# Moving the end of a mixture-of-experts stage into the attention stage that follows it

**Profile.** One profiled execution on the slowest core, in us unless ns is written; L12 is line 12 of the kernel. 1 busy time (PEld: TensorE's weight loads), 2 busy tenths in 40 slices (PEclk: granted clock), 3 DMA queues, 4 the chain that ended last, 5 costly groups with the idle time before them and its releaser, 6 DMA issues. The chain is left out here.

```text
span 1696.3 us, 30747 instructions
## 1 busy us (share of the span) xinstructions
PE 1483.6 (87%) x11059; PEld 1085.3 (64%) x11059; DVE 1009.1 (59%) x2372; ACT 854.9 (50%) x1876; POOL 672.6 (40%) x779
## 2 busy tenths in 40 slices
PE   4589999899887999996849999899998899879996
PEld 3256676566774677675737877877877467635554
DVE  6656647666476799994045554366645412546665
ACT  5455555655547877772524444544444323225552
POOL 3397715977133677872130000100003522123334
PEclk8789999999998899997959999999998899969998
DMA  7300000000204765616243000000000110200000
GB/s 217 98 14 14 13 14 1 14 13 19 89 1 62 87 73 81 80 41 139 74 126 93 1 1 1 1 2 1 1 1 1 35 48 20 62 4 2 2 2 26
DMA packets 80943, 66.58 MB, mean 39 GB/s; under 512 B 28283, under 2 KB 67242, under 8 KB 80814
## 3 DMA queue, kind: packets, MB, share of 16 engines
q1 hardware_dynamic: 71198, 57.24, 16.4%
q0 software_dynamic: 2688, 5.53, 1.1%
q10 hardware_dynamic: 6928, 2.12, 0.6%
HBM read 48.89 MB, written 11.71 MB: 36 GB/s over the span
## 5 line engine op out<-in xcount | busy, mean ns | idle before, releaser
L1557 POOL TENSOR_TENSOR inject<-delta_x,b_rows 128x512 f32<-128x512 f32 x128 | 160.2, 1277 | 65.1 <-DVE delta_x L1854 37.5
L1881 DVE TENSOR_TENSOR_SCAN state<-bank,inject 128x512 f32<-128x512 f32 x128 | 150.1, 1209 | 7.5 <-issue 5.2
L2314 POOL TENSOR_TENSOR ve<-mv,eps 128x1 f32<-128x1 f32 x32 | 6.1, 190 | 336.0 <-DVE mv L2462 336.0
L1786 ACT ACTIVATE bank<-delta,a_neg 128x255 f32<-128x255 f32 x256 | 108.9, 473 | 6.8 <-DVE state L1881 6.1
L2423 ACT ACTIVATE Z<-bank 128x512 f32<-128x512 f32 x64 | 34.7, 594 | 127.9 <-PE bank L2376 127.9
L2400 ACT ACTIVATE U<-bank 128x512 f32<-128x512 f32 x128 | 74.7, 593 | 41.1 <-PE bank L2337 40.1
L1661 PEld LDWEIGHTS bank<-tabs,by_token 128*128 128x128 f32 x512 | 68.7, 198 | 25.0 <-issue 15.1
L632 POOL TENSOR_TENSOR rotated<-rot_cos,rot_sin 128x512 f32<-128x512 f32 x52 | 65.8, 1269 | 46.0 <-DVE rot_sin L1001 46.0
L3613 DVE TENSOR_REDUCE top<-bank 128x2 f32<-128x512 f32 (+1 forms) x96 | 61.9, 686 | 35.6 <-PE bank L3317 17.8
L1797 ACT ACTIVATE by_token<-bank,c_cols 128x256 f32<-128x256 f32 x128 | 53.7, 470 | 50.5 <-PE bank L1635 50.2
L638 POOL TENSOR_TENSOR inv_norm<-sum_sq,neghalf 128x16 f32<-128x16 f32 x26 | 76.1, 2925 | 3.9 <-POOL sum_sq L636 0.8
(11 more groups left out here) (575 smaller groups left out, 4126.7 us busy)
## 6 DMA issues: line engine op xcount, KB each, us to landing
b_rows<-rows_dram SPq DMA_DIRECT2D x32, 512.0 KB, 9.0
v<-v SPq DMA_DIRECT2D x32, 130.0 KB, 2.3
by_token<-zero SPq DMA_DIRECT2D x8, 256.0 KB, 3.3
moe_w<-in_L_ffn_rg_dram SPq DMA_DIRECT2D x1, 2048.0 KB, 8.4
moe_w<-in_L_ffn_ru_dram SPq DMA_DIRECT2D x1, 2048.0 KB, 13.7
x_with_id<-by_token SPq DMA_DIRECT2D x16, 128.0 KB, 2.4
wqkv<-in_L_ffn_wqkv_dram SPq DMA_DIRECT2D x2, 768.0 KB
rows<-padded SPq DMA_DIRECT2D x5, 258.0 KB, 4.6
```

The costliest lines, as they stand in the source:

```text
L1557: pool.tensor_tensor(dB[:, n % R, :, :], dx[:, :, seq(n)], both(b_all[:, q % 4, n % CH, :]), ALU.mult).then_inc(s.inject.sem, 1)
L1786: last = act.activation(dA[n % RD][:, c, 1:L], delta[:, c, i * L + 1:(i + 1) * L], ACT.Exp, scale=a_neg[:, c, k:k + 1])
L1881: dve.tensor_tensor_scan(flat(h[:, n % R, :, :]), flat(dA[n % RD]), flat(dB[:, n % R, :, :]), 0.0, ALU.mult, ALU.add).then_inc(s.state.sem, 1)
```

**Timings so far.**

| what | value |
| --- | --- |
| time, median of 3 runs | 1695.76 us (1693.24 to 1698.86) |
| profiled execution | 1698.1 us, its span 1696.3 us |
| PE busy | 1483.6 us (87%) |
| PEld busy | 1085.3 us (64%) |
| DVE busy | 1009.1 us (59%) |
| ACT busy | 854.9 us (50%) |
| POOL busy | 672.6 us (40%) |
| mean granted TensorE clock | 0.939 of full speed |

**Task.**

```python
def _L1_ffn_ref(x, w_router, w_gate, w_up, w_down):
    ...
    slot = jnp.where(accepted, top1 * C + pos, E * C)
    buf = jnp.zeros((E * C + 1, H), dtype=x.dtype).at[slot].set(xt)
    buf = buf[:E * C].reshape(E, C, H)
    g = jnp.einsum('ech,ehf->ecf', buf, w_gate)
    u = jnp.einsum('ech,ehf->ecf', buf, w_up)
    y = jnp.einsum('ecf,efh->ech', jax.nn.silu(g) * u, w_down)
    out_tok = y.reshape(E * C, H)[jnp.clip(slot, 0, E * C - 1)]
    out_tok = jnp.where(accepted[:, None], out_tok * gate[:, None], 0.0)
    return (xt + out_tok).reshape(B, S, H)
...
x = _layernorm(x + _L1_ffn_ref(x, L1_ffn_w_router, L1_ffn_w_gate, L1_ffn_w_up, L1_ffn_w_down), axis=-1)
x = _layernorm(x + _L2_attn_ref(x, ...), axis=-1)   # first step: attention over groups of 32 tokens
```

**Modification.** The gathers, the combination with `x`, the norm, the transposes and the copies to `xT` leave the block of the experts and go into the block of the attentions, in four groups of four tiles. The first group (two batches) stands ahead of the first attention. The other three stand in the units of its first turn: VectorE combines group k+1 at the end of unit k and normalises it at the start of unit k+1, TensorE transposes it at the end of that unit, and ScalarE copies it. The reciprocal root is now a power on GpSimd, as in the attention, and no square root on ScalarE. The doubling of `x` moves into the expert steps. The gathered rows and the normalised ones take the room of tiles that the block's multilayer perceptron uses later, and SyncE waits for all gathers before it loads the weights of the layer after. The removed code of VectorE, ScalarE and TensorE is the one printed above and is left out here.

```diff
@@ stage_switch_experts: ScalarE
+                    if 2 <= j < 6:
+                        of = net.x_tok[:, (j - 2) * 512:(j - 1) * 512]
+                        act.activation(of, of, ACT.Copy, scale=2.0).then_inc(s.doubled.sem, 1)
                 copy_y(act, STEPS - 1)
-                for g in range(4):
-                    of = net.x_tok[:, g * 512:(g + 1) * 512]
-                    act.activation(of, of, ACT.Copy, scale=2.0).then_inc(s.doubled.sem, 1)
...
@@ stage_switch_experts: GpSimd
-                pool.wait_ge(stored, 16 * STEPS)
-                pool.wait_ge(s.slots.sem, s.slots.at(0, 2))
-                for t in range(NT):
-                    if t == RUN:
-                        for batch in range(t // TPB):
-                            pool.wait_ge(arrived[batch], 16 * TPB)
-                    pool.indirect_dma_start(yg[:, t, :], None, net.slots_out[0],
-                                            bass.IndirectOffsetOnAxis(ap=gather[:, t:t + 1], axis=0)).then_inc(arrived[t // TPB], 16)
...
@@ new functions, ahead of attention
+MOE_PAIRS = B // 2
+MOE_SPEC = f"index:1 combined:{NT} stats:{NT} agg:{MOE_PAIRS} var_eps:{MOE_PAIRS} rstd:{MOE_PAIRS} xn_ready:{MOE_PAIRS} xnT_ready:{MOE_PAIRS} x_updated:{MOE_PAIRS} "
+
+
+def gathered_rows(net, s, r, arrived):
+
+    PT = 2 * TPB
+    gate, places = gates_of(net)
+    tiles = lambda q: range(PT * q, PT * (q + 1))
+    st, mv, ve, rstd, yg, xn = r.st, r.mv, r.ve, r.rstd, r.yg, r.xn
+
+    def normed(pool, q):
+        of = slice(PT * q, PT * (q + 1))
+        pool.wait_ge(s.agg.sem, s.agg.at(0, q + 1))
+        pool.tensor_tensor(ve[:, of], mv[:, of, 1], net.eps[:, 0:PT], ALU.add).then_inc(s.var_eps.sem, 1)
+        pool.wait_ge(s.var_eps.sem, s.var_eps.at(0, q + 1))
+        pool.tensor_tensor(rstd[:, of], ve[:, of], net.neghalf[:, 0:PT], ALU.pow).then_inc(s.rstd.sem, 1)
+
+    def on_gpsimd(pool):
+        pool.tensor_copy(r.index[:, :], places).then_inc(s.index.sem, 1)
+        pool.wait_ge(net.stored, 16 * (E1 // 4))
+        pool.wait_ge(s.index.sem, s.index.at(0, 1))
+        for t in range(NT):
+            if t == RUN - TPB:
+                normed(pool, 0)
+            if t == RUN:
+                for batch in range(t // TPB):
+                    pool.wait_ge(arrived[batch], 16 * TPB)
+            pool.indirect_dma_start(yg[:, t, :], None, net.slots_out[0],
+                                    bass.IndirectOffsetOnAxis(ap=r.index[:, t:t + 1], axis=0)).then_inc(arrived[t // TPB], 16)
+        normed(pool, 1)
+
+    def combine(dve, q):
+        for t in tiles(q):
+            if t % TPB == 0:
+                dve.wait_ge(arrived[t // TPB], 16 * TPB)
+            dve.scalar_tensor_tensor(yg[:, t, :], yg[:, t, :], gate[:, t:t + 1], net.x_tok[:, t * P:(t + 1) * P], ALU.mult, ALU.add)\
+                .then_inc(s.combined.sem, 1)
+        for t in tiles(q):
+            dve.wait_ge(s.combined.sem, s.combined.at(0, t + 1))
+            dve.bn_stats(st[:, t, :], yg[:, t, :]).then_inc(s.stats.sem, 1)
+        for t in tiles(q):
+            dve.wait_ge(s.stats.sem, s.stats.at(0, t + 1))
+            last = dve.bn_aggr(mv[:, t, :], st[:, t, :])
+        last.then_inc(s.agg.sem, 1)
+
+    def normalise(dve, q):
+        dve.wait_ge(s.rstd.sem, s.rstd.at(0, q + 1))
+        dve.wait_ge(s.xnT_ready.sem, s.xnT_ready.at(0, q))
+        for t in tiles(q):
+            last = dve.tensor_scalar(xn[:, t % PT, :], yg[:, t, :], mv[:, t, 0:1], rstd[:, t:t + 1], ALU.subtract, ALU.mult)
+        last.then_inc(s.xn_ready.sem, 1)
+
+    def turn_rows(pe, q, to):
+        pe.wait_ge(s.xn_ready.sem, s.xn_ready.at(0, q + 1))
+        for t in range(PT):
+            last = pe.transpose(to[:, t * P:(t + 1) * P], xn[:, t, :], net.tab("ident"))
+        last.then_inc(s.xnT_ready.sem, 1)
+
+    def update(act, q, of):
+        act.wait_ge(s.xnT_ready.sem, s.xnT_ready.at(0, q + 1))
+        act.activation(net.xT[:, q * 2 * L:(q + 1) * 2 * L], of[:, :], ACT.Identity).then_inc(s.x_updated.sem, 1)
+
+    def updated(eng, q):
+        eng.wait_ge(s.x_updated.sem, s.x_updated.at(0, q + 1))
+
+    return group(normed=normed, on_gpsimd=on_gpsimd, combine=combine, normalise=normalise, turn_rows=turn_rows, update=update, updated=updated)
+
+
-def attention(net, s, b, w, mask, src, dst, w_res, pb_rows, bias_bank, ready):
+def attention(net, s, b, w, mask, src, dst, w_res, pb_rows, bias_bank, ready, moe=None):
...
@@ attention: GpSimd
+        for k in range(K):
+            unit(0, k)
+            if moe and k < K - 2:
+                moe.normed(pool, k + 2)
+        with pool.Fori(1, TURNS) as i:
...
@@ attention: TensorE, ScalarE, VectorE
+                    if moe and first and k >= 2:
+                        moe.updated(pe, k - 1)
                     project(i, k - 1)
...
                     pe.matmul(bank[4 + b][:, :], x_tok[blk, k % 2, :], A[blk, k % 2, :], start=True, stop=True).then_inc(s.z_ps.sem, 1)
+                if moe and first and k >= 1:
+                    pe.wait_ge(s.y_sum.sem, s.y_sum.at(0, k))
+                    moe.turn_rows(pe, k, bank[3])
+            if moe and first:
+                moe.updated(pe, K - 1)
...
+                if moe and first and k >= 1:
+                    moe.update(act, k, bank[3])
...
+                if moe and first and k >= 1:
+                    moe.normalise(dve, k)
...
+                if moe and first and k < K - 1:
+                    moe.combine(dve, k + 1)
...
@@ second_layer
+        arrived = [net.for_good.enter_context(nc.semaphore(net.name("rows_in"))) for _ in range(B)]
+        in_tiles = lambda ap: ap.rearrange("p (t d) -> p t d", d=D)
+        moe_rooms = group(index=ctx.enter_context(nc.sbuf_tensor(net.name("places"), [P, NT], I32)), **norms("moe")._asdict(),
+                          yg=in_tiles(relu_rooms.hid[:, :, :, :].rearrange("p k c t -> p (k c t)")),
+                          xn=in_tiles(relu_rooms.z[:, :, :].rearrange("p k t -> p (k t)")))
+        moe = gathered_rows(net, part(s, "moe_"), moe_rooms, arrived)
...
-                       lambda act, first, k: None)
+                       lambda act, first, k: moe.updated(act, k // K) if first else None, moe)
...
+                for batch in arrived:
+                    sp.wait_ge(batch, 16 * TPB)
...
+                moe.on_gpsimd(pool)
                 la.on_gpsimd(pool)
...
+                moe.turn_rows(pe, 0, bank[6])
                 la.begin_tensor(pe)
 
                 def biases_kept(pe):
                     for kept in (s_la.pb_rows, s_sa.pb_rows, s_lf.b2, s_pf.b2):
                         pe.wait_ge(kept.sem, kept.at(0, 1))
+                    moe.updated(pe, 0)
...
-                la.begin_scalar(act)
                 lf.keep_bias(act)
                 pf.keep_bias(act)
+                moe.update(act, 0, bank[6])
+                la.begin_scalar(act)
...
+                moe.combine(dve, 0)
+                moe.normalise(dve, 0)
                 la.on_vector(dve)
...
```

More of the change, by code:

```diff
@@ L76 @@
     pass
-OTHER_SIGNALS = 54
+OTHER_SIGNALS = 62
 def two_pools(nc, net):
@@ L1962, in counts_before, with gates_of @@
     link(dve.tensor_tensor(flat(pre), flat(pre), inside, ALU.add))
+def gates_of(net):
+    return net.w_in[:, 0:NT], net.w_in[:, NT:2 * NT]
 def stage_switch_experts(nc, net, io):
@@ L1973, in stage_switch_experts @@
         before, ones = (sb(k, [P, P], BF16) for k in ("before", "ones16"))
-        top, tot, inv, gate, index, acc, pos, slot, offset = (sb(k, [P, NT]) for k in (
-            "top", "total", "inv", "gate", "index", "accepted", "pos", "slot", "offset"))
-        scatter, gather = sb("scatter", [P, NT], I32), sb("gather", [P, NT], I32)
+        top, tot, inv, index, acc, pos, slot, offset = (sb(k, [P, NT]) for k in (
+            "top", "total", "inv", "index", "accepted", "pos", "slot", "offset"))
+        scatter = sb("scatter", [P, NT], I32)
+        gate, gather = gates_of(net)
         KT = SLOTS // P
@@ L1979, in stage_switch_experts @@
         act_g, hid = sb("act_g", [P, 2, 4 * C1]), sb("hid", [P, 2, 4 * C1])
-        y, yg = sb("y", [P, E1, D]), sb("y_token", [P, NT, D])
-        st, mv, root, rstd = sb("n_st", [P, NT, 6]), sb("n_mv", [P, NT, 2]), sb("n_root", [P, NT]), sb("n_rstd", [P, NT])
-        xn = sb("n_xn", [P, 2, TPB, D])
+        y = sb("y", [P, E1, D])
         STEPS = E1 // 4
@@ L1985, in stage_switch_experts @@
         s = open_stage(nc, net, f"v:80 tables:1 fold_ps:{2 * GROUPS} fold_sb:{2 * COPIES} w_res:2 shifted:1 exp:1 hot:1 counts:1 slots:2 rowsT_ps:5 rowsT:5 g_ps:{STEPS} u_ps:{STEPS} "
-                       f"silu:{STEPS} hid:{STEPS} y_ps:{STEPS} y_sb:{STEPS} doubled:4 combined:{NT} stats:{NT} agg:{B} root:{B} rstd:{B} "
-                       f"xn_ready:{B} xnT_ready:{B} x_updated:{B} "
+                       f"silu:{STEPS} hid:{STEPS} y_ps:{STEPS} y_sb:{STEPS} doubled:4 "
                        + in_parts("heads_in", 2, 64) + in_parts("parts_in", SLOTS // P // 4, 16))
```

(12 more changed lines are left out.)

**Outcome.** The kernel now needs 0.53% more time.

The changed kernel took 1705.47 us, median of 6 runs (1704.02 to 1706.2), beside 1695.49 us for the kernel before (6 runs): a ratio of 1.0053, 95% interval 1.0042 to 1.0064, so slower by some 9 us by the ratio (the two medians lie 10.0 us apart). Its profiled execution took 1706.2 us, with a span of 1704.4 us.

A forecast was written before the change was run, and what follows sets the result against it. No engine was taken as full where the change acts: a chain of gather, combination, norm and transpose bounds the front, TensorE the attention behind. The sum -16 + 15 + 2, about 1 us slower, gave 1696.5 us, range 1689 to 1703.

The forecast's parts named there:

- +2 for transposes and copies of the last group: End of the attention's first turn: the last group's transposes and copy cost about 2 us more.
- The front: Last expert copy to first attention scores: four tiles suffice instead of sixteen, so the attention begins earlier, 16 us gained.
- The length of VectorE's insert: Between two units of the first round: combination and statistics 2.45, power with sum 1.4, normalisation 1.1, some 5 us.
- they count in full: 15 us: Three first-round transitions: 5 us each delay maximum, exponential and the copies for which TensorE already waits, 15 us in all.
- the +1 of the forecast: Whole kernel: -16 + 15 + 2, about 1 us slower, the front's gain paid back in the first round.
- The rival named: First-round transitions: 2 us or more of insert hides behind TensorE, block ends without delay, 1688 us; chance of faster 0.24.

**Why the prediction was wrong.**

The forecast was 1696.5 us, range 1689 to 1703, from a sum of -16 in front, +15 for VectorE's work in three transitions and +2 for transposes and copies of the last group. The kernel took 1705.5 us, slower by 0.42 to 0.64%.

**The front: right.** The prediction let the attention begin 16 us earlier, because four tiles suffice and the other twelve come later. From the last expert copy to the first scores it was 25.66 us instead of 41.03, a gain of 15.4 us. One term in it was too small: the end of the block and the start of the next delay the first gather by 3.0 us (5.40 us after the last expert copy, 2.42 before), where 1.6 was assumed; the steps behind it were a little shorter than assumed and made up for part of that.

**The length of VectorE's insert: right.** The prediction put 5 us of combination, statistics, power and normalisation ahead of each maximum, and said that they delay TensorE in full because it already waits for ScalarE's copies behind the exponential. In the second unit VectorE's insert ran for 4.65 us, and TensorE waited 4.58 us for these copies, where it had waited nothing in this unit before and 0.18 us in later ones. (Normalising four tiles was put at 1.1 us, where twice the 0.62 us it was taken from makes 1.24; it took 1.11.) With VectorE's and GpSimd's part of the three groups left out, and all transposes and copies kept, the waits went and the first turn cost 2.2 us more than before instead of 22.6. These 2.2 us are the transposes, copies and waits, 1.7 of them behind the last group, where the prediction had put about 2.

**What failed: "they count in full: 15 us".** The step took the wait to be all that it costs, with TensorE's work behind it at its old pace. But the idle wait costs a second time. The granted clock fell in it and was 0.50 in the 5 us that followed in the second unit: eight matmuls took 2.08 us instead of 1.16, sixteen 3.50 instead of 1.95. With 26 useless transposes filling each wait, and nothing else altered but the place of one wait for a copy, the clock stayed at 1.00, these matmuls took 1.16 and 1.95 us, three units became 7.0 us shorter together, and the kernel took 1696.1 us (ratio 0.9993 to the kernel before). So the term was mis-sized: the three transitions and the last group cost 22.6 us and not 17. Of these, 7.0 us are lost clock, which the forecast put at nothing, 2.2 the transposes and copies, and the rest, 13.4 us, the waits themselves, where 15 was forecast. Without the lost clock these stages come to +0.2 us, beside the +1 of the forecast; that this lies so close is in part luck, as the front gained 0.6 us less than forecast and the waits cost 1.6 us less.

**The rival named.** The strongest way to the other side, VectorE's insert hiding behind TensorE's work, did not happen: the insert stands in the chain, at most 0.6 us of it hid in a unit and not 2, and the end of the block cost 3.0 us.

**The main cause of the measured outcome.** The group's work on VectorE stands between two units, ahead of the maximum on which the whole unit hangs. It makes TensorE wait 4.2 to 4.6 us in each of three units and run at half its clock for some 5 us behind each wait. With the transposes and copies of the moved work, that is 22.6 us lost against 15.4 won. With the very same instructions moved into the gap behind the transpose of the probabilities, where VectorE otherwise waits for the projection, the kernel took 1681.25 us, ratio 0.9903 to the kernel before; the steps of the first turn were then 9.3 to 12.0 us.

**What stays open.** From the last expert copy to the sixth scores the changed kernel is 7.2, 8.0 and 5.0 us above the kernel before in three profiles. In the third, whose single run took no longer than the kernel before (1698.28 beside 1698.45 us), the clock behind the waits fell less (0.66 to 0.70 over 5 us, not 0.50 to 0.53), and no run shows why. The timed differences are 9.0 and 9.7 us by the ratios, with intervals that hold 7.2 and 8.0; the rest lies outside these stages and no run separates it. Such a rest goes both ways. With VectorE's and GpSimd's part left out, this stretch was 13.5 us shorter than before and the time 10.0 us; with that work moved into the gap, 12.5 and 16.5 us. So these two times don't rank the two kernels in these stages; in the profile of the former the expert steps had begun at the low clock and took 28.4 us, not 21.9. Why the end of the block costs 3.0 us more was not tried.

**What to carry to other kernels.**

Work put into the idle time of an engine has to go where that engine idles, not only into a loop in which it has time to spare: VectorE was busy for 37.0 of the 79.0 us of that stretch, and yet 4.65 us cost everything ahead of the maximum and next to nothing behind the transpose. Price a new wait of TensorE of some 4 us twice, once for its length and once for the work behind it at the lower clock; here that was 2.3 us on top of some 4.3 in each unit, and between 1.4 and 2.7 us over three profiles of the same kernel. And a gain in front of a loop is safe only if the deferred work is traced into the chain of that loop.

**What the runs showed that was not expected.**

- A single wait of 4.2 to 4.6 us, with TensorE busy ahead of it at a granted clock of 1.00, was followed by 5 us at 0.50 to 0.53 in the first profile of the changed kernel; in another, waits of 3.9 to 4.2 us were followed by 0.66 to 0.70.
- Filling the wait with useless transposes (3.00 us of work in a wait of about 4.1) made the kernel faster than leaving TensorE idle: 1696.1 against 1705.5 us, each beside its own runs of the kernel before (ratios 0.9993 and 1.0053).
- The first expert steps, whose TensorE work is the same in all these kernels, took 21.9 us in five of eight profiles and 26.3 to 28.4 us in three. In the 7 us that begin 2.6 us ahead of them the granted clock was 0.87 in the profile of before and 0.50 in the first one of after. Two of the kernels were profiled again unaltered, and in both the start changed.
- GpSimd's power took 0.55 us for one column, 1.04 for four and 2.92 for sixteen: near the estimate made from the first and the last (1.0).
